# Rows fetched expert by expert, candidates of three groups chosen on GpSimd, and two bfloat16 parts made there

### What does this kernel compute?

```python
xf = layernorm(x).reshape(-1, 128)                     # 2048 tokens
gate_logits = selu(xf @ gate_wi + gate_bi) @ gate_wo + gate_bo
topv, topi = top_k(gate_logits, 2)                     # of 128 logits; experts are indices 0..7
topv = topv / sum(topv, -1)
onehot = (topi[..., None] == arange(8))
w = einsum('nk,nke->ne', topv, onehot)
h = selu(einsum('nh,ehf->enf', xf, exp_wi) + exp_bi[:, None, :])
out_e = einsum('enf,efh->enh', h, exp_wo) + exp_bo[:, None, :]
out = einsum('enh,ne->nh', out_e, w)
x = x + out
```

### Which lines change?

1. The choice of experts for the first three groups (indices to 0/1 marks, and their sum) moves from one step over 16 tiles on VectorE to a step for each group on GpSimd; VectorE chooses for the last group alone. The weights are made in three parts. The top two of a group are found in two halves, and the gate's logits of a group stand between the halves of the next group's hidden products.
2. One count is loaded instead of two, the rank and the slot take one instruction each instead of two or three, the members are copied before the counts are loaded, and OC is cleared during the gate.
3. VectorE compares for one expert at a time, a row number is one copy from PSUM, GpSimd fetches an expert's rows as soon as they are known, and rows are transposed and evacuated expert by expert, by VectorE alone. The comparisons of all experts stand ahead of the first SELU.
4. The transposes of G1 move into the experts' part, between the sums of slots; the sum for the weights of slots stands after the second hidden product and not after the third.
5. GpSimd makes the second and third bfloat16 part for the first three pairs of outputs; VectorE keeps the last pair.

```diff
             pool.wait_ge(f_done, 1)
-            pool.wait_ge(vs_done, 1)
...
+            pool.wait_ge(vs_done, 3)
+            weights(slice(2 * TG, T))
...
-                    for b in range(NB2):
-                        pool.wait_ge(rows_done, k * NB2 + b + 1)
+                    for e in range(E):
+                        pool.wait_ge(rows_done, k * E + e + 1)
                         pool.sem_inc(pool_seen, 1)
-                        fetch_rows(b, k)
+                        pool.indirect_dma_start(XR[:, e, :], None, x2_dram, bass.IndirectOffsetOnAxis(row_i[:, e:e + 1], 0),
+                                                bounds_check=B * L - 1).then_inc(d_xr[e], 16)
+                    for i in range(NY - 1):
+                        es = slice(2 * i, 2 * i + 2)
+                        pool.wait_ge(yr_done, k * NY + i + 1)
+                        pool.sem_inc(pool_seen, 1)
+                        nc.gpsimd.tensor_copy(Y3[:, 1, es], Yr[:, i % 2]).then_inc(ym_done, 1)
+                        pool.wait_ge(ym_done, k * (NY - 1) + i + 1)
+                        pool.sem_inc(pool_seen, 1)
+                        nc.gpsimd.tensor_tensor(Y3[:, 2, es], Yr[:, i % 2], Y3[:, 1, es], ALU.subtract).then_inc(yp_done, 1)
```

VectorE, from the counts to the first SELU:

```diff
             dve.wait_ge(g1_zero, 1)
             pick_candidates()
             count_rounds()
+            members_out(1)
             dve.wait_ge(cnt_done, 1)
-            outer = dve.value_load(cnt_i[0:1, 0:1], min_val=1, max_val=P // CAND)
-            inner = dve.value_load(cnt_i[0:1, 1:2], min_val=1, max_val=MAXRI)
+            rounds = dve.value_load(cnt_i[0:1, 0:1], min_val=1, max_val=MAXRI)
...
-                for b in range(NB2):
-                    pick_slots(b)
-                    rows_of_slots(b)
-                dve.wait_ge(g2_done, k * NB2 + NB2)
+                pick_slots(0)
+                row_of_slots(0)
+                pick_slots(1)
+                for e in range(2, E - 1):
+                    pick_slots(e)
+                    row_of_slots(e - 1)
+                evac_xg(0)
+                pick_slots(E - 1)
+                row_of_slots(E - 2)
+                row_of_slots(E - 1)
+                dve.wait_ge(g2_done, k * E + E)
                 ilink(nc.vector.tensor_scalar(slot[:, :, :], slot[:, :, :], -float(CAP), None, ALU.add))
+                evac_xg(1)
+                evac_xg(2)
                 dve.wait_ge(ws_mm, k + 1)
```

The order of TensorE's work:

```diff
             for g in range(1, NG):
-                for c in range(FC):
-                    hidden(g, c)
+                hidden(g, 0)
+                hidden(g, 1)
+                logits(g - 1, 0)
+                logits(g - 1, 1)
+                hidden(g, 2)
+                hidden(g, 3)
                 if g < NG - 1:
                     n2_transposes(g + 1)
-                logits(g - 1)
+                logits(g - 1, 2)
+                logits(g - 1, 3)
...
                 sums_of_slots(0)
+                g1_transposes(0)
+                sums_of_slots(1)
+                g1_transposes(1)
+                sums_of_slots(2)
+                weights_of_candidates()
+                sums_of_slots(3)
                 g2_transposes(0)
-                sums_of_slots(1)
+                sums_of_slots(4)
+                sums_of_slots(5)
+                rows_transposed(0)
+                sums_of_slots(6)
                 g2_transposes(1)
-                rows_transposed(0)
                 hidden(0)
-                sums_of_slots(2)
+                sums_of_slots(7)
+                rows_transposed(1)
+                g2_transposes(2)
                 hidden(1)
-                rows_transposed(1)
-                sums_of_slots(3)
+                rows_transposed(2)
+                weights_of_slots()
                 hidden(2)
-                weights_of_slots()
-                g2_transposes(2)
+                g2_transposes(3)
+                rows_transposed(3)
+                output(0)
                 hidden(3)
-                g2_transposes(3)
-                output(0)
-                rows_transposed(2)
-                hidden(4)
...
+                for e in range(4, E):
+                    rows_transposed(e)
+                    output(e - 3)
+                    hidden(e)
+                output(E - 3)
```

More of the change, by code:

```diff
@@ L65, in build @@
     MAXRI = T * CAND // CAP
-    assert (L, D, NB, HD, P // CAND, CAP) == (64, P, 32, 8, TG, P)
+    assert (L, D, NB, HD, P // CAND, CAP) == (64, P, 32, 8, TG, P) and MAXRI == P // CAND
+    FAR = 4.0 * B * L
     st = ExitStack()
@@ L477, in _ @@
             nc.gpsimd.memset(G1[:, :, :].rearrange("p t n -> p (t n)").bitcast(F32), 0.0).then_inc(g1_zero, 1)
-            pool.wait_ge(f_done, 1)
-            pool.wait_ge(vs_done, 1)
[L480 to L489, removed]
+            def choose_ahead(g):
+                ts = tiles(g)
+                pool.wait_ge(i8_done, g + 1)
+                link(nc.gpsimd.tensor_copy(i2f[:, ts, :], i8[:, ts, 0:2]))
+                for k_ in range(2):
+                    last = nc.gpsimd.tensor_tensor(eq[:, k_, ts], i2f[:, ts, k_:k_ + 1].broadcast_to([P, TG, E]),
+                                                   exp_iota[:, :].unsqueeze(1).broadcast_to([P, TG, E]), ALU.subtract)
+                link(last)
+                link(nc.gpsimd.tensor_tensor(eq[:, :, ts], eq[:, :, ts], eq[:, :, ts], ALU.mult))
+                link(nc.gpsimd.tensor_scalar(eq[:, :, ts], eq[:, :, ts], 1.0, -1.0, ALU.min, ALU.mult))
+                link(nc.gpsimd.tensor_scalar(eq[:, :, ts], eq[:, :, ts], 1.0, None, ALU.add))
+                link(nc.gpsimd.tensor_tensor(XW[:, ts, MEMB:LABELS_AT], eq[:, 0, ts], eq[:, 1, ts], ALU.add))
+                link(nc.gpsimd.tensor_scalar(hit[:, 0:2, :].rearrange("p k t -> p t k"), i2f[:, ts, :], -1.0, float(E), ALU.mult, ALU.add))
+                link(nc.gpsimd.tensor_scalar(hit[:, 0:2, :], hit[:, 0:2, :], 0.0, 1.0, ALU.max, ALU.min))
+                link(nc.gpsimd.tensor_tensor(hit[:, 2, :], hit[:, 0, :], hit[:, 1, :], ALU.add))
+                nc.gpsimd.tensor_scalar(Ub[:, ts], hit[:, 2, :], 1.0, None, ALU.min).then_inc(chosen, 1)
+                pool.wait_ge(chosen, g + 1)
@@ new lines, in weights @@
+            def weights(ts):
+                n = ts.stop - ts.start
+                link(nc.gpsimd.tensor_tensor(w2[:, ts, :], v8[:, ts, 0:2], vs[:, ts].unsqueeze(2).broadcast_to([P, n, 2]), ALU.mult))
+                for k_ in range(2):
+                    last = nc.gpsimd.tensor_tensor(we[:, k_, ts], eq[:, k_, ts], w2[:, ts, k_:k_ + 1].broadcast_to([P, n, E]), ALU.mult)
+                link(last)
+                link(nc.gpsimd.tensor_tensor(Wt[:, ts, :], we[:, 0, ts], we[:, 1, ts], ALU.add))
+                w3 = [XW[:, ts, s_ * E:(s_ + 1) * E] for s_ in range(3)]
+                link(nc.gpsimd.tensor_copy(w3[0], Wt[:, ts, :]))
+                link(nc.gpsimd.tensor_tensor(Wr[:, ts, :], Wt[:, ts, :], w3[0], ALU.subtract))
+                link(nc.gpsimd.tensor_copy(w3[1], Wr[:, ts, :]))
+                nc.gpsimd.tensor_tensor(w3[2], Wr[:, ts, :], w3[1], ALU.subtract).then_inc(w3_done, 1)
@@ L490, in _ @@
+            for g in range(NG - 1):
+                choose_ahead(g)
+                if g < 2:
+                    pool.wait_ge(vs_done, g + 1)
+                    weights(tiles(g))
+            pool.wait_ge(f_done, 1)
+            pool.wait_ge(vs_done, 3)
+            weights(slice(2 * TG, T))
             pool.wait_ge(d_rows, 16 * NG)
[L492 to L496, removed]
@@ L713, in _ @@
             act.wait_ge(cnt_done, 1)
[L714 to L718, removed]
+            rounds = act.value_load(cnt_i[0:1, 0:1], min_val=1, max_val=MAXRI)
+            with act.Fori(0, rounds) as ro:
+                with act.Fori(ro * rounds, ro * rounds + rounds) as k:
                     experts(k)
@@ L887, in places_of_maxima, with shares, choose_last @@
                 return last
[L889 to L894, removed]
+            def shares(ts):
+                link(nc.vector.tensor_tensor(vs[:, ts], v8[:, ts, 0], v8[:, ts, 1], ALU.add))
+                nc.vector.reciprocal(vs[:, ts], vs[:, ts]).then_inc(vs_done, 1)
+            def choose_last():
+                ts = tiles(NG - 1)
                 link(nc.vector.tensor_copy(i2f[:, ts, :], i8[:, ts, 0:2]))
                 for k_ in range(2):
-                    last = nc.vector.tensor_tensor(eq[:, k_, ts], i2f[:, ts, k_:k_ + 1].broadcast_to([P, T, E]), e_(exp_iota), ALU.is_equal)
+                    last = nc.vector.tensor_tensor(eq[:, k_, ts], i2f[:, ts, k_:k_ + 1].broadcast_to([P, TG, E]),
+                                                   exp_iota[:, :].unsqueeze(1).broadcast_to([P, TG, E]), ALU.is_equal)
                 link(last)
@@ L914, in _ @@
                         after_attention(T - 1, None)
-                    if g == 3 and c == 0:
-                        link(places_of_maxima(1, every))
+                    if g >= 1 and c in (1, FC - 1):
```

(112 more changed lines are left out.)

191 lines of the change are left out of this document (80 added, 111 removed).

### What did one profiled run look like?

The page is one execution under the profiler, slowest core; times in us unless marked ns, Lnnn a source line. Parts: engine busy times, 40 slices in busy tenths (PEclk is TensorE's granted clock), DMA queues, the critical chain, the costliest instruction groups (busy, mean ns, idle before and its releaser), DMA issues.

```text
span 216.8 us, 6303 instructions
## 1 busy us (share of the span) xinstructions
PE 181.8 (84%) x2548; PEld 140.7 (65%) x2548; DVE 158.0 (73%) x402; ACT 110.4 (51%) x218; POOL 45.6 (21%) x65
## 2 busy tenths in 40 slices
PE   2778639887999999999999999999983649787994
PEld 2455318475777777777777655876923539677993
DVE  6499995899977877797777748678795703766755
ACT  3288853543354474438444599687220616765500
POOL 7353998000000200020002006000005355200000
PEclk9999976999999999999999999999998556999999
DMA  5993699218992958997100010100000021200006
GB/s 142 249 213 101 136 346 390 60 39 284 281 326 60 313 123 214 355 390 271 43 3 3 0 51 0 51 5 0 0 0 5 2 46 21 32 3 0 0 3 194
DMA packets 30372, 25.76 MB, mean 119 GB/s; under 512 B 8820, under 2 KB 24455, under 8 KB 30344
## 3 DMA queue, kind: packets, MB, share of 16 engines
q1 hardware_dynamic: 28056, 24.06, 37.4%
q0 software_dynamic: 256, 0.52, 1.5%
q10 hardware_dynamic: 2032, 0.79, 1.5%
HBM read 17.76 MB, written 2.36 MB: 93 GB/s over the span
## 4 chain that ended last, share of the span: by engine, by line
PE 49%; DVE 28%; issue 7%; ACT 7%; DMA 4%; POOL 2%; SPq 1%; DVEq 1%; ACTq 0%; POOLq 0%
PE pair L1175 7%; PE pair L1259 5%; PE pair L1189 5%; PE pair L1307 5%; PE pair L1214 4%; PE pair L1202 4%; PE pair L1421 4%; DVE mx L846 4%; PE pair L1437 3%; PE pair L1447 2%; DVE PR L849 2%; DMA b_rows<-in_L_xattn_bv_dram 2%; ACT PR L624 2%; DVE early L742 2%; PE pair L1228 2%
## 5 line engine op out<-in xcount | busy, mean ns | idle before, releaser
L404 POOL TENSOR_TENSOR rstd<-vare,half_neg 128x4 f32<-128x4 f32 x8 | 9.6, 1195 | 98.8 <-DVE vare L798 90.1
L624 ACT ACTIVATE PR<-PR 128x1024 f32<-128x1024 f32 x16 | 16.9, 1057 | 24.9 <-DVE PR L849 24.9
L1175 PE MATMUL pair<-BD,OH 128*128 128x64 bf16 x768 | 26.3, 196 | 3.2 <-DVE OH L764 2.9
L1175 PEld LDWEIGHTS pair<-BD,OH 128*128 128x128 bf16 x768 | 25.6, 100 | 5.0 <-DVE BD L838 3.7
L631 ACT ACTIVATE PT<-pair 128x512 f32<-128x512 f32 x32 | 17.4, 595 | 17.8 <-PE pair L1202 17.7
L846 DVE TENSOR_REDUCE mx<-pair 128x16 f32<-128x1024 f32 x16 | 19.4, 1211 | 3.3 <-PE pair L1189 3.2
L1189 PE MATMUL pair<-KD,QT 64*64 64x256 f32 x256 | 21.4, 409 | 0.1
L1214 PEld LDWEIGHTS pair<-VD,PT 128*64 128x64 f32 x512 | 16.3, 138 | 6.3 <-issue 6.3
L1202 PE MATMUL pair<-ident,PR 128*128 128x128 f32 x128 | 17.0, 276 | 3.6 <-ACT PR L624 3.2
L849 DVE TENSOR_TENSOR PR<-pair,mx 128x1024 f32<-128x1024 f32 x16 | 19.6, 1224 | 0.5
L1202 PEld LDWEIGHTS pair<-ident,PR 128*128 128x128 f32 x128 | 14.1, 141 | 6.6 <-ACT PR L624 5.8
(11 more groups left out here) (200 smaller groups left out, 345.3 us busy)
## 6 DMA issues: line engine op xcount, KB each, us to landing
BB<-bins_dram SPq DMA_DIRECT2D x16, 512.0 KB, 6.8
KD<-x2r SPq DMA_DIRECT2D x2, 2048.0 KB, 10.2
w_ei<-in_L_ffn_exp_wi_dram SPq DMA_DIRECT2D x8, 256.0 KB, 5.7
w_eo<-in_L_ffn_exp_wo_dram SPq DMA_DIRECT2D x8, 256.0 KB, 6.9
w_ei<-in_fside_BxSx_dram SPq DMA_DIRECT2D x8, 192.0 KB, 4.7
X<-in_x_dram SPq DMA_DIRECT2D x4, 256.0 KB, 6.7
KD<-KT SPq DMA_DIRECT2D x32, 32.0 KB, 2.6
x_dram<-XN SPq DMA_DIRECT2D x4, 256.0 KB, 2.9
```

Source lines behind the costliest of these rows:

```text
L624: nc.scalar.activation(PR[:, t % 2], PR[:, t % 2], ACT.Exp).then_inc(exp_done, 1)
L1175: mm(o, OH[:, t % 2, i * P:(i + 1) * P], BD[:, s], start=(i8_ == 0 and s == 0), stop=False, skip_group_check=True)
```

### How long did it take before?

| | before |
|---|---|
| time, median of 3 runs | 219.88 us (218.99 to 220.13) |
| the profiled execution: its own time | 218.58 us |
| its span | 216.8 us |
| its mean granted TensorE clock | 0.945 |
| busy TensorE (PE) | 181.8 us, 84% of the span |
| busy VectorE (DVE) | 158.0 us, 73% |
| busy ScalarE (ACT) | 110.4 us, 51% |
| busy GpSimd (POOL) | 45.6 us, 21% |
| chain of waits by engine | PE 49%, DVE 28%, issue 7%, ACT 7%, DMA 4%, POOL 2% |

### What happened to the run time?

New time over old: 0.9576, so faster.

| | before | after |
|---|---|---|
| time, median of 10 runs | 218.76 us | 210.82 us (207.7 to 211.69) |
| ratio to the kernel before | | 0.9576, 95% interval 0.9525 to 0.9626 |
| profiled execution: time, span | 218.58, 216.8 us | 209.01, 207.2 us |
| its mean granted TensorE clock | 0.945 | 0.984 |
| busy GpSimd | 45.6 us | 64.2 us |

The change makes the kernel faster by 4.2%, which is 0.0424 x 218.76 = 9.3 us, where 5 were forecast. The medians of all runs differ by 7.9 us; the ratio is of fast runs, without five of the changed kernel's ten (211.09 to 211.69 us, granted clock 0.949 to 0.965). In the changed kernel's own runs the time goes with the mean granted clock: 207.7 us at 0.990, 211.6 us at 0.949. The profiled one, at 0.984, is among its faster ones.

A forecast was written before the change was run, and what follows sets the result against it. No engine was full; a chain from choice of experts through counts, comparison and row fetch to the first product set the time. First products 4 us and weights about 5 us earlier, mostly reaching the end, gave 214.8 us (212.6 to 217.4).

The forecast's parts named there:

- The first products begin 4 us earlier: Chain from choice of experts to first expert's product: shorter steps and single fetches start the first products 4 us earlier.
- The choice of experts gives 0.9 us: Before the counts: choosing for four tiles instead of sixteen saves about 0.6 us, an earlier third group some 0.3 us.
- The last group of the gate ends 0.8 us later: End of the gate: its last group ends 0.8 us later, counted against the gain.
- The weights of the slots come about 5 us earlier: Sum for the slots' weights: now after two products, not three, about 5 us before 183.78 us.
- TensorE has 24 to 25 us of work behind them either way: Behind the weights of the slots: 24 to 25 us of full-clock work either way, so most gain reaches the end.
- worth little by themselves: GpSimd's two small operations per pair: free VectorE 0.7 us each, but hidden behind other products, so worth little.
- 1.2 us of idle time taken out: Behind the weights: early rows remove about as much idle time as one more hidden product adds (1.2 us).
- The way to a slower kernel: GpSimd's fetches and VectorE's comparisons slow each other, a fetch taking 2.5 us, not 1.4: 221.5 us; chance of slower 0.03.

### Why was the prediction wrong in size?

The forecast was 5 us less, 214.8 us, with a range down to 212.6; the kernels' ratio is 0.9576 (9.3 us of 218.76) and the median 210.8 us. The sum started from 219.88 us, the median of three runs; over ten runs the kernel before takes 218.76 us, which is 1.1 us of the distance to the forecast time. The direction and the larger part of the mechanism were right, and the gain was put too small, mainly by a term held at nothing.

The main cause of the measured outcome is that TensorE stood idle for less time: from the start of the gate's second group, from which all times here count, to the products back to the tiles it was idle for 12.9 of 77.65 us before and for 5.6 of 68.77 us after. So 7.3 of the 8.9 us gained there are idle time; no engine did notably less work (TensorE was busy 181.8 us in all before and 180.6 us after). The first expert's product began 4.3 us earlier, since the chain of single steps ahead of it is shorter. The sum for the weights of the slots came 6.7 us earlier, of which 1.1 us is only that one hidden product now stands behind it. Behind it, to the products back to the tiles, another 2.2 us were gained, in spite of that product.

Undone one at a time, three parts of the change cost to the end: the sums of slots of experts 4 to 7 moved back behind the first two products 4.1 us, the bfloat16 parts back on VectorE 1.3 us, and the second load of the count, the late copy of the members and the clearing of OC back in the chain 1.2 us. That is 6.6 us of the 8.8 that the two traces show, if they add up, which no run shows; comparison and fetch expert by expert, the new choice and the gate's new order were not undone by themselves.

- **"The first products begin 4 us earlier": the size was met (4.3 us), but in part by luck.** The forecast's own terms, as it lists them, come to 3.2 us at most: 4.0 for the steps, 1 for no longer waiting for two fetches, less 1 for transposes and 0.8 for the gate. Measured piece by piece, the 4.3 us are 0.5 at the end of the gate (forecast: 0.8 lost), none in the choice (0.9), 0.3 from there to the last count (no term), 2.0 from the last count to the first comparison for slots (1.8), 0.8 to the first fetch (0.7 to 1.3), and 0.8 to the first product (1 for one fetch in place of two, less 1 for transposes). So the largest piece was right and the others missed in opposite directions. With the second load, the late copy and the clearing put back the first product came 1.4 us later and the end 1.2 us later, so the chain has next to no slack.
- **"The choice of experts gives 0.9 us": it gave nothing.** It took 2.01 us before and after. The step missed that GpSimd, working through the third group's choice, would be the last to be waited for, 0.5 us behind VectorE. With the clearing of OC taken out of the gate, GpSimd was not the last, and the choice took 1.50 us.
- **"The last group of the gate ends 0.8 us later": its indices came 0.46 us earlier.** TensorE's last logits did end later (27.1 us after the second group's start in place of 25.9), but VectorE, which now takes the top two of each group in halves, had the last index soon after them.
- **"The weights of the slots come about 5 us earlier": too small, 6.7 us measured.** From the first product to the weights 2.4 us were gained where the forecast had 1. With TensorE's waits filled by idle products, which held the clock in both kernels, the gain there is 1.1 us (4.2 and 3.0 us), so the forecast had this right but for the clock, which it took as it was. In the changed kernel TensorE was steadily busy from 171 us and at full clock before 175 us, so that the second product took 1.16 us and not 2.05. Having the rows early matters for that: with the sums of slots of experts 4 to 7 moved back behind the first two products, the first product came as early and the kernel was 4.1 us slower to the end; with TensorE's waits also filled, only 2.1 us. About half of that price is the clock.
- **"TensorE has 24 to 25 us of work behind them either way", with the bfloat16 parts on GpSimd "worth little by themselves": the step that failed.** From the weights to the products back it was 25.8 us before and 23.6 us after. TensorE was busy 22.0 us of it before and 22.7 us after, so its idle time fell by 2.8 us, from 3.78 to 0.95. The forecast had 1.2 us of idle time taken out, to make up for the product moved there, and the parts at nothing. With the parts put back on VectorE the stretch took 25.15 us, so they bring 1.5 us; the other 1.3 us of idle time are near the forecast's 1.2. TensorE did not wait for the parts themselves, but VectorE had the evacuation of the next expert's rows queued behind them, and TensorE waited 1.28 us for it in place of 0.25.
- **The clock is not the reason for the surplus as a whole.** In this stage half clock lasted 17 us before and 7 us after, but with idle products in the waits, which kept the granted clock at 1.00 there in both kernels, the change still gained 8.0 us of the 8.8.
- **The way to a slower kernel** (a fetch of 2.5 us beside the comparisons) did not come: fetches beside comparisons took 1.35 to 1.42 us, those without 1.01.
- **Open.** The remaining 0.6 us behind the weights (1.3 us of idle time gone, less 0.7 us of work moved there) were not split further. The attention, which the change does not touch, ended 0.8 us earlier in the changed kernel's trace. The clock goes with that: between 20 and 40 us it was full there, and at half for 7 of the 20 us before. The windows of 20 to 40 us, before and then changed:

```profile
20.00:40.00 20.00, 14.55 (x212) 9.21 (x210) 16.28 (x45) 10.82 (x18) 16.43 (x25) 0.83 0.80 256
```

```profile
20.00:40.00 20.00, 13.88 (x213) 8.50 (x214) 17.88 (x52) 12.72 (x23) 16.61 (x25) 1.00 0.82 262
```

Over all eight traces the gate's second group starts at 130.95 us with no half clock in the attention, at 131.6 to 132.4 us with 3 to 7 us of it, and at 132.7 to 134.8 us with 10 us. Why the same attention runs at half clock in one execution and not in another, no run shows.

### What carries over to other kernels?

Where a short chain of small steps separates two busy stages, add up the steps one by one, and then ask what else hangs on its end: here the gain grew from 4.3 us at the first product to 8.8 us at the end, since TensorE, with the rows at hand and few waits between its products, was back at full clock after the first of them and idle for 0.95 us in place of 3.78 behind the weights of the slots. An operation that is off the critical path by its result can still be on it by its place in the engine's order; look at what stands behind it in the queue before calling it worth nothing. Work moved to another engine can also become what is waited for: the choice of three groups on GpSimd was ready 0.5 us after VectorE's own, and the choice as a whole gained nothing. And when two traces are compared, count from an event behind the last unchanged stage, or the scatter of that stage is taken for an effect.

### What did the runs show of the hardware?

GpSimd's small operations stretch while VectorE works on operands in SBUF. The timeline of the changed kernel, VectorE clearing OC and making two SELUs beside the first group's choice:

```profile
141.66 0.48 DVE L967 MEMSET OC<- 128x512 f32 x1
141.67 1.76 POOL L486 TENSOR_TENSOR eq<-i2f,exp_iota 128x32 f32<-128x32 f32 x2
142.06 1.27 DVE L939 SCALAR_TENSOR_TENSOR SG<-GE,GR 128x512 f32<-128x512 f32 x2
...
157.36 0.44 POOL L486 TENSOR_TENSOR eq<-i2f,exp_iota 128x32 f32<-128x32 f32 x2
```

The same two operations took 1.76 us there and 0.44 us beside VectorE's reading of PSUM and its searches for maxima. In the kernel without the clearing of OC in the gate they took 0.82 us, and GpSimd was through with the third group 0.6 us earlier (29.2 in place of 29.85 us after the start of the second group's hidden products). So the clearing, moved out of the chain where it cost 0.50 us, came back in large part through GpSimd. The Trainium skill, "GPSIMD Engine Reference", section "1. Specifications", says that GpSimd's way to SBUF is shared with VectorE, with contention from instructions in a two-port mode or with two SBUF inputs; the trace agrees, 1.76 against 0.44 us beside a clearing and two instructions with two SBUF inputs, and 0.82 us without the clearing. The fetches fit it as well: 1.38 and 1.42 us for the first two beside comparisons with two SBUF inputs, 1.01 us for the last four.

TensorE's granted clock, once at half, stayed there for 17 us where the products came with waits between them (the kernel before, and the one with the sums of slots moved back behind the first two products), and for 7 us in the changed kernel, where TensorE was busy without a pause from 171 us on. With the same order of products it was 3 us in the kernel with all bfloat16 parts on VectorE and 10 us in the one with the second load, the late copy and the clearing back in the chain, so these lengths scatter from one execution to the next. Idle products of 128x128x128 in bfloat16 kept it at 1.00 in this stage, 110 of them spread over the waits of the kernel before and 41 over those of the changed one.
